# First four mask tiles of the first attention built ahead, and a ring of eight mask tiles

### What is the reference?

```python
N, IN, D, H, SLOPE = 4096, 512, 128, 4, 0.2
# layer 0
support = (inputs @ weight).reshape(N, H, D).transpose(1, 0, 2)
f1 = jnp.einsum('hnd,hdo->hn', support, weight_u)[:, None, :]
f2 = jnp.einsum('hnd,hdo->hn', support, weight_v)[:, :, None]
logits = f1 + f2
w = jnp.where(logits >= 0, logits, SLOPE * logits)
masked = w * adjacency[None]
mask = masked != 0
attn = jax.nn.softmax(jnp.where(mask, masked, -1e30), axis=-1) * mask
out = jnp.einsum('hij,hjd->hid', attn, support)
...
x = layernorm(x + out + bias + inputs @ proj_w + proj_b)
# layer 1
h = x @ edge_w
e = jnp.where(adj > 0, h @ h.T, -9e15)
output = adj * (softmax(x @ node_w, axis=0) * softmax(e, axis=1)) @ (x @ weight)
x = layernorm(x + output + bias)
```

### What was edited?

Four things are changed. (1) `front` makes, after the high halves of tiles 21 to 24, the signs of the first eight tiles of attention (four pairs); after the low halves of tiles 24 to 27 VectorE makes their edges, and after those of 24 and 25 also the first four mask tiles. (2) The ring has eight mask tiles in two allocations, `k.mask[0]` and `k.mask[1]`, and VectorE waits for tile t-8. (3) `attend0` starts with signs at q=2 and masks at q=1, and it finishes the open tiles 30 and 31 one after quad 2 and one after quad 3, where both were after quad 0. (4) To make room, the step from one part of `xs` to the next is 130 elements, not 132, some tiles are at other addresses, and two semaphores are merged into others.

```diff
--- before.py
+++ after.py
@@ -40,7 +40,7 @@
 NIC = N // IC
 IT = IC // P
 XW = DH + 1
-XP = DH + 4
+XP = DH + 2
 NQ = NT // 4
 EPS = 1e-5
 SHIFT = 40.0
@@ -60,6 +60,7 @@
 OPEN = 2
 CAST_STEP = 3
 NK = 4
+SIGNS_AT, EDGES_AT, MASKS_AT = (21, 22, 23, 24), (24, 25, 26, 27), (24, 25)
 KEYS = [[2 * (t - BEHIND), 2 * (t - BEHIND) + 1] if BEHIND <= t < BEHIND + 8 else
         [t - 1] if BEHIND + 8 <= t < NT - LATE else [] for t in range(NT - LATE)]
 KEYS.append(list(range(NT - LATE - 1, NT)))
@@ -169,8 +170,16 @@
     w_peak = m("w_peak", [P, 6], FP32, 4)
     w_scale = m("w_scale", [P, 6], FP32, 4)
     assert m.at <= nc.sbuf_usable_end, m.at
-    assert m.at <= k.attend_at + 25 * 1024, m.at
-    den = nc.alloc_sbuf_tensor_at("den16", [P, H, NT, 4], F16, offset=k.attend_at + 25 * 1024)
+    attend = Map(nc, k.attend_at + 2 * IC * 4)
+    k.sign = [attend("sign0", [P, 2, 2, IC], BF16, 2), None]
+    k.part = attend("part", [P, 2, IT, XW], FP32, 4)
+    k.mask = [None, attend("mask1", [P, 4, 2, IC], BF16, 2)]
+    k.mask[0] = attend("mask0", [P, 4, 2, IC], BF16, 2)
+    assert m.at <= attend.at, m.at
+    k.sign[1] = attend("sign1", [P, 2, 2, IC], BF16, 2)
+    den = attend("den16", [P, H, NT, 4], F16, 2)
+    k.y_at = (nc.sbuf_usable_end - IT * D * 4) // 32 * 32
+    assert attend.at <= k.y_at, (attend.at, k.y_at)
     m = Map(nc, aT_at)
     rows = m("rows", [P, NR, 2, D], F16, 2)
     w0T = m("w0T", [P, H, D], FP32, 4)
@@ -207,9 +216,9 @@
     aT_in = sem("p0_aT_in")
     scaled, x_high, x_low, mm, y_done, s_hi, s_lo, f_ps, f_done = (sem("p0_" + n) for n in (
         "scaled", "x_high", "x_low", "mm", "y_done", "s_hi", "s_lo", "f_ps", "f_done"))
-    steps, local_done, g_out, arg_done, e_done, fac_done, f2_ps, f2_sb, f2_out, l1_local, l1_out = (
+    steps, local_done, g_out, arg_done, e_done, fac_done, f2_ps, f2_sb, f2_out = (
         sem("p0_" + n) for n in ("steps", "local_done", "g_out", "arg_done", "e_done", "fac_done",
-                                 "f2_ps", "f2_sb", "f2_out", "l1_local", "l1_out"))
+                                 "f2_ps", "f2_sb", "f2_out"))
 
     x_t = x.rearrange("(t p) d -> p t d", p=P)
     y_t = y0_dram.rearrange("(t p) d -> p t d", p=P)
@@ -257,6 +266,7 @@
 
     k.open_high, k.open_low, k.open_den = high, low, denominators
     k.all_low, k.open_done = s_lo, sem("p0_open_done")
+    first_sign, first_made = sem("p0_first_sign"), sem("p0_first_made")
 
     with nc.Block() as block:
 
@@ -311,7 +321,7 @@
                     "i p -> (i p)").partition_broadcast(P)).then_inc(k.f2_in[h], 16)
             for q in range(NQ):
                 if q == NQ // 2:
-                    sp.wait_ge(l1_local, 2)
+                    sp.wait_ge(local_done, 3)
                 turn_quad(q)
             sp.wait_ge(aT_in, NT // 4 * 16)
             for i, n in enumerate((NT - LATE, LATE)):
@@ -342,8 +352,8 @@
                     pool.wait_ge(mm, NT + CAST_STEP * i)
                 nc.gpsimd.dma_start(bf_dram[0:IC, i * N // NK:(i + 1) * N // NK],
                                     adj[0:IC, i * N // NK:(i + 1) * N // NK]).then_inc(k.cast[0][i], 16)
-            pool.wait_ge(l1_local, 2)
-            nc.gpsimd.partition_all_reduce(l1_max, l1_peak, P, RMAX).then_inc(l1_out, 1)
+            pool.wait_ge(local_done, 3)
+            nc.gpsimd.partition_all_reduce(l1_max, l1_peak, P, RMAX).then_inc(g_out, 1)
 
         @block.tensor
         def _(pe):
@@ -545,6 +555,14 @@
                 if t == STORED_BY:
                     act.wait_ge(y_stored[1], LATE * 16)
                 high(act, t)
+                if t in SIGNS_AT:
+                    pair = SIGNS_AT.index(t)
+                    if pair == 0:
+                        act.wait_ge(k.f2_in[0], 16)
+                    for j in range(2):
+                        last = nc.scalar.activation(k.sign[pair // 2][:, pair % 2, j, :], k.f2b[:, 0, :], ACT.Sign,
+                                                    bias=f12[:, 0, 2 * pair + j:2 * pair + j + 1])
+                    last.then_inc(first_sign, 1)
 
         @block.vector
         def _(dve):
@@ -709,14 +727,32 @@
                     i = (t - 3) // 4
                     dve.wait_ge(l1_in, 32)
                     nc.vector.tensor_reduce(out=l1_peak[:, i:i + 1], in_=w_sb[:, i, :], axis=AX.X,
-                                            op=ALU.max, apply_absolute_value=True).then_inc(l1_local, 1)
+                                            op=ALU.max, apply_absolute_value=True).then_inc(local_done, 1)
                 if t == 16:
-                    dve.wait_ge(l1_out, 1)
+                    dve.wait_ge(g_out, 2)
                     power_of_two(link, small[:, 16:18], l1_max, PEAK)
                     link(lambda v: v.reciprocal(small[:, 18:20], small[:, 16:18]))
                     link(lambda v: v.tensor_scalar(k.inv_e2, k.inv_e2, k.inv_e2, None, ALU.mult))
                 if t % 8 == 7:
                     denominators(dve, t - 7)
+                if t in EDGES_AT:
+                    pair = EDGES_AT.index(t)
+                    if pair == 0:
+                        dve.wait_ge(aT_in, NT // 4 * 16)
+                    dve.wait_ge(first_sign, pair + 1)
+                    both = flat(k.sign[pair // 2][:, pair % 2, :, :])
+                    nc.vector.tensor_tensor(out=both, in0=both, in1=flat(k.aT[:, 2 * pair:2 * pair + 2, :]),
+                                            op=ALU.mult).then_inc(first_made, 1)
+                if t in MASKS_AT:
+                    pair = MASKS_AT.index(t)
+                    dve.wait_ge(first_made, 2 * pair + 1)
+                    for j in range(2):
+                        for br, op in ((0, ALU.max), (1, ALU.min)):
+                            last = nc.vector.tensor_scalar(
+                                k.mask[0][:, 2 * pair + j, br, :], k.sign[0][:, pair, j, :], 0.0,
+                                k.qm[:, br, 0, 2 * pair + j:2 * pair + j + 1], op, ALU.mult)
+                    last.then_inc(first_made, 1)
+            dve.wait_ge(first_made, len(EDGES_AT) + len(MASKS_AT))
 
 
 def power_of_two(link, out, peak, room):
@@ -760,11 +796,8 @@
     aT = k.aT
     f2b = k.f2b
     m.at += 2 * IC * 4
-    part = m("part", [P, 2, IT, XW], FP32, 4)
-    sign = m("sign", [P, 4, 2, IC], BF16, 2)
-    mask = m("mask", [P, 4, 2, IC], BF16, 2)
-    assert m.at <= k.attend_at + 25 * 1024, m.at
-    k.y_at = m.at = (nc.sbuf_usable_end - IT * D * 4) // 32 * 32
+    part, sign, mask = k.part, k.sign, k.mask
+    m.at = k.y_at
     y = m("y", [P, IT, D], FP32, 4)
     assert m.at <= nc.sbuf_usable_end, m.at
 
@@ -807,7 +840,7 @@
 
 
 
-    SIGN0, EDGE0, MASK0, FREE0, Y0 = 17, 2, 7, 4, 1
+    SIGN0, EDGE0, MASK0, FREE0, Y0 = 17, 2, 7, 8, 1
 
     y0_r = y0_dram.rearrange("(c i p) d -> p c i d", i=IT, p=P)
     x1_r = x1_dram.rearrange("(c i p) d -> p c i d", i=IT, p=P)
@@ -994,7 +1027,7 @@
                             br, it = i // IT, i % IT
                             begin = first and t4 == 0 and pt == 0 and i % 3 == 0
                             end = last_quad and t4 == 3 and pt == 1
-                            op = nc.tensor.matmul(slot(h % 2, i), mask[:, t4, br, it * P:(it + 1) * P],
+                            op = nc.tensor.matmul(slot(h % 2, i), mask[q % 2][:, t4, br, it * P:(it + 1) * P],
                                                   xs[:, h, bass.ds(q * 4 + t4, 1), br, pt, 0:XW].rearrange(
                                                       "p a n -> p (a n)"),
                                                   start=begin, stop=end, skip_group_check=True)
@@ -1017,7 +1050,7 @@
 
         @block.scalar
         def _(act):
-            act.sem_inc(s["sign_done"], SIGN0)
+            act.sem_inc(s["sign_done"], SIGN0 + 4)
 
             def signs(c, h, q):
 
@@ -1025,7 +1058,7 @@
 
                     act.wait_ge(s["mask_done"], ((c * H + h) * NP + q * 2 + u - 3) * 2 + MASK0)
                     for j in range(2):
-                        last = nc.scalar.activation(sign[:, q % 2 * 2 + u, j, :], f2b[:, h % 2, :], ACT.Sign,
+                        last = nc.scalar.activation(sign[q % 2][:, u, j, :], f2b[:, h % 2, :], ACT.Sign,
                                                     bias=k.f12[:, h, bass.ds(q * 4 + 2 * u + j, 1)])
                     last.then_inc(s["sign_done"], 1)
 
@@ -1044,10 +1077,10 @@
                     pc, ph = (c, h - 1) if h else (prev, H - 1)
                     act.wait_ge(f2_in[h % 2], (c * 2 + h // 2) * 16 + 16)
                     for q in range(NQ):
-                        signs(c, h, q)
-                        if (c, h, q) == (0, 0, 0):
-                            for t in range(NT - OPEN, NT):
-                                k.open_high(act, t)
+                        if (c, h, q) > (0, 0, 1):
+                            signs(c, h, q)
+                        if c == h == 0 and 2 <= q < 2 + OPEN:
+                            k.open_high(act, NT - OPEN + q - 2)
```

(29 more changed lines are left out.)

### Where does the old version spend its time?

The page is one execution under the profiler, slowest core; times in us unless marked ns, Lnnn a source line. Parts: engine busy times, 40 slices in busy tenths (PEclk is TensorE's granted clock), DMA queues, the critical chain, the costliest instruction groups (busy, mean ns, idle before and its releaser), DMA issues. The chain is left out here.

```text
span 2423.0 us, 57899 instructions
## 1 busy us (share of the span) xinstructions
PE 2366.5 (98%) x23701; PEld 1627.1 (67%) x23701; DVE 1635.6 (68%) x4514; ACT 1446.7 (60%) x2520; POOL 260.0 (11%) x337
## 2 busy tenths in 40 slices
PE   6998999999999999999999899999999999999999
PEld 3544999999999999999644454545545444444444
DVE  6688999999999999999764233333333344445553
ACT  3357788888888888889532344444444444544552
POOL 0000000000000000000000111111121112222331
PEclk9999999999999999999999999999999999999999
DMA  8795263636373737343353265656666677889995
GB/s 227 182 152 111 46 115 80 115 80 115 81 115 82 118 81 115 81 80 111 84 116 77 83 148 134 143 142 145 154 163 158 173 169 186 198 208 215 226 241 137
DMA packets 630954, 326.30 MB, mean 135 GB/s; under 512 B 475800, under 2 KB 572832, under 8 KB 628640
## 3 DMA queue, kind: packets, MB, share of 16 engines
q1 hardware_dynamic: 609552, 280.65, 49.8%
q0 software_dynamic: 16896, 33.56, 8.5%
q10 hardware_dynamic: 4240, 8.39, 1.1%
HBM read 182.46 MB, written 91.29 MB: 113 GB/s over the span
## 5 line engine op out<-in xcount | busy, mean ns | idle before, releaser
L997 PE MATMUL bank<-xs,mask 128*128 128x129 f16 x16384 | 943.4, 220 | 13.7 <-DVE mask L1098 11.6
L997 PEld LDWEIGHTS bank<-xs,mask 128*128 128x128 bf16 x16384 | 931.4, 98 | 26.1 <-DVE mask L1098 23.2
L1028 ACT ACTIVATE sign<-f2b,f 128x512 bf16<-128x512 f32 x1024 | 671.8, 722 | 152.4 <-DVE mask L1098 147.6
L1603 PE MATMUL bank<-v,pT 128*128 128x512 f16 x3072 | 688.3, 379 | 0.0
L1098 DVE TENSOR_SCALAR mask<-sign,qm 128x512 bf16<-128x512 bf16 x2048 | 599.8, 346 | 7.3 <-PE bank L997 0.6
L1603 PEld LDWEIGHTS bank<-v,pT 128*128 128x128 f16 x3072 | 300.2, 98 | 332.2
L1576 PE MATMUL bank<-hT 128*128 128x512 f16 (+3 forms) x1728 | 365.4, 361 | 2.3 <-PEq L1198 2.3
L1088 DVE TENSOR_TENSOR sign<-sign,aT 128x1024 bf16<-128x1024 bf16 x512 | 349.8, 683 | 6.7 <-ACT sign L1028 6.7
L1638 ACT ACTIVATE e_row<-bank 128x512 f32<-128x512 f32 (+2 forms) x136 | 76.0, 559 | 462.2 <-DVE cmax L1706 462.2
L1706 DVE CUSTOM_DVE_ANT_0 pr<-bank,neg 128x512 f32<-128x512 f32 (+3 forms) x144 | 93.0, 646 | 373.6 <-PE bank L1576 373.3
L1576 PEld LDWEIGHTS bank<-hT 128*128 128x128 f16 x1728 | 165.6, 98 | 180.6 <-issue 2.8
(11 more groups left out here) (162 smaller groups left out, 1450.5 us busy)
## 6 DMA issues: line engine op xcount, KB each, us to landing
adj_scratch<-in_adj_dram POOLq DMA_DIRECT2D x32, 1024.0 KB, 10.4
neg<-adj_scratch SPq DMA_DIRECT2D x256, 128.0 KB, 2.6
e_scratch<-e_col SPq DMA_DIRECT2D x112, 256.0 KB, 2.4
pr<-e_scratch SPq DMA_DIRECT2D x15, 1024.0 KB, 5.8
y_scratch<-x_in SPq DMA_DIRECT2D x32, 256.0 KB, 3.0
f2b<-f_scratch SPq DMA_DIRECT2D x32, 256.0 KB, 3.2
y<-y_scratch SPq DMA_DIRECT2D x8, 1024.0 KB, 11.9
x_scratch<-y SPq DMA_DIRECT2D x8, 1024.0 KB, 4.8
```

The lines of the kernel that those rows point to most:

```text
L997: op = nc.tensor.matmul(slot(h % 2, i), mask[:, t4, br, it * P:(it + 1) * P], xs[:, h, bass.ds(q * 4 + t4, 1), br, pt, 0:XW].rearrange("p ...
L1028: last = nc.scalar.activation(sign[:, q % 2 * 2 + u, j, :], f2b[:, h % 2, :], ACT.Sign, bias=k.f12[:, h, bass.ds(q * 4 + 2 * u + j, 1)])
L1603: last = nc.tensor.matmul(bank[6 + t % 2][:], pT[:, g // 2, a, g % 2 * 4 + j, :], v[:, b, g * 4 + j, :], start=(g == 0 and j == 0 and a == b),
```

### How fast was the old version?

| | |
|---|---|
| median of 3 runs | 2426.4 us (2424.16 to 2427.02) |
| profiled execution | 2424.76 us, span 2423.0 us, granted TensorE clock 0.994 |
| busy over the span | PE 98%, DVE 68%, ACT 60%, POOL 11% |
| last product of the support stage ends | 222.46 us |
| VectorE's last low half in `front` ends | 221.68 us |
| first product of the first attention starts | 225.75 us |
| last product of the first attention starts | 1179.4 us |
| L997 PE MATMUL, 16384 products | 943.4 us busy, 13.7 us idle before them |
| L1098 DVE masks, 2048 | 599.8 us busy, 346 ns mean |
| L1088 DVE edges, 512 | 349.8 us busy, 683 ns mean |

### What happened to the run time?

The kernel now needs 0.87% less time.

| | before | after |
|---|---|---|
| median | 2426.43 us (6 runs, 2424.16 to 2427.02) | 2404.15 us (6 runs, 2400.64 to 2406.31) |
| profiled execution | 2424.76 us, span 2423.0 | 2403.17 us, span 2401.4 |
| granted TensorE clock | 0.994 | 0.994 |
| products of the first attention | 943.4 us busy | 931.6 us busy |

The ratio after to before is 0.9913, 95% interval 0.9903 to 0.9922: 22.3 us faster by the medians. The forecast was 2409 with a range of 2401 to 2420.

What follows compares the result with a forecast made beforehand. In the first attention TensorE and VectorE were taken as almost equally loaded, with VectorE's bunched work overrunning a four-tile lead. 2426.4 - 11 (ring) - 6.5 (opening) = 2408.9; predicted 2409 us, range 2401 to 2420.

Steps and rivals of the forecast that it cites:

- The ring: First attention: eight mask tiles instead of four carry VectorE's bunched work around heads 0 and 1, winning 11 us together.
- the term for the last chunk: Last chunk of the first attention: the deeper ring wins 2.5 us, against 1.4 us for each of six chunks.
- TensorE's own chunk: First attention: TensorE free-running does 1009 products in 57 us, so a chunk of 128 tiles takes 115.7 us.
- The price of building ahead: Support stage's end: edges and masks cost VectorE about 4.7 us; it ends near 226, TensorE waits about 4 us.
- The gap before tile 16: Opening of the first attention: the open low halves cost one further gap of 1 to 2 us.
- The opening: Start of the first attention: about 6.5 us lost in place of 13, so 6.5 us won.
- the four masks that lie ready: Start of the first attention: four masks lie ready after the change; their edges and masks cost VectorE about 4.7 us.
- The strongest way to a slower kernel: xs's 260-byte step or new mask addresses slow each of 16384 products by 2 ns: 33 us, giving 2442; chance slower 0.05.

### Why was the prediction right, and where its terms were off?

**The main cause.** The time from TensorE's last product of the support stage to its first of the second layer, here called the attention stretch, fell from 957.5 to 936.6 us. Of these 20.9 us the ring of eight mask tiles gives 13.2: with the ring alone, and the opening as before, the stretch is 944.4 us (2413.4 us in all). The new opening gives the other 7.7. The forecast's two terms were 11 and 6.5, in the same order. The remaining 0.6 us of the spans' difference is where the support stage happened to end. All these stretches are read from one trace of each kernel. The two halves are not independent: the new opening with a ring of four takes 953.3 us, a gain of only 4.2.

**The ring: forecast 11 us, measured 13.2.** The forecast said that VectorE and TensorE need nearly the same time for a chunk of the first attention, that VectorE's extra work is bunched around heads 0 and 1 (the dense stretch, from the end of head 0 to the start of head 1), and that a lead of four tiles doesn't carry it over. This was right, and was shown in three ways. With only the ring put back to four the period of a chunk went from 116.1 back to 117.7 us, at unchanged addresses, and the kernel took 2423.2 us. With a ring of four and 1.5 us of VectorE work a chunk taken out of the dense stretch it fell to 116.2; with 1.6 us taken out of heads 2 and 3 it stayed at 117.7. And six tiles gave the same 116.1 as eight.

What was mis-sized is the term for the last chunk. By the starts of TensorE's products, the ring alone gave 8.8 us in chunks 1 to 6 (1.8 in the first of them, 1.4 in each other), where six times 1.4 were forecast; nothing in chunk 0, which has no finished chunk to normalize and is 0.3 us longer; and 4.6 us in the last chunk, where 2.5 were forecast. In the last chunk the loss before was spread over three heads: heads 1, 2 and 3 took 30.3, 30.4 and 32.0 us, with the ring of eight 29.0, 29.0 and 30.0. VectorE's timeline before shows other work there, in heads 2 and 3:

```profile
1133.17 0.74 DVE L908 SCALAR_TENSOR_TENSOR w_parts<-w_sb,small,w_parts 128x512 f16<-128x512 f32 x1
...
1153.99 0.68 DVE L878 TENSOR_TENSOR y<-part,y 128x512 f32<-128x512 f32 x1
1154.60 0.68 DVE L1115 SCALAR_TENSOR_TENSOR x_rows<-x_in,x_rows 128x512 f16<-128x512 f32 x1
```

Four such weight instructions and four for rows of x, about 0.7 us each, prepare the second layer: a second bunch beside the one that the forecast counted. That this bunch is the cause is read from the timeline; no run took it out. With a ring of six the last head took 31.8 us, with eight 30.0, so there the deeper ring is still worth something.

The forecast also took 115.7 us for TensorE's own chunk from 1009 products in 57 us. Such a window counts some four products that started before it: 1005 start in it. Without a wait a chunk takes 116.2 us in the changed kernel (four heads of 29.05), so TensorE now runs at its own rate.

**The price of building ahead: right.** The forecast had VectorE end the support stage near 226 us and TensorE wait about 4 us. It ended at 225.25 and TensorE waited 3.91. In that stage VectorE had 0.43 us of slack a tile, and four edges and four masks went into its last tiles; no engine starts the next stage before the last is through.

**The gap before tile 16: wrong.** One further gap of 1 to 2 us was forecast there, and none came. In its place TensorE's first tiles ran slower: after 3.91 us of idle time the granted clock was 0.62 (so partly the 1.2 GHz level) from 226 to 230 us, which cost 1.6 us in all and let VectorE reach tile 16 in time. VectorE wrote that tile's mask here:

```profile
240.47 0.72 DVE L1131 TENSOR_SCALAR mask<-sign,qm 128x512 bf16<-128x512 bf16 x2
```

At full rate from 225.73 TensorE would have been through with the sixteen tiles before it at 240.2, and the mask was ready at 241.2; so without the slow clock a gap of about 1 us would have come (an estimate from these rows). The size was right, then, but it was lost another way. The Trainium skill, page "TensorE: Matmul & The Clock Gate", section "What's actually happening", says that idleness halves the array's clock, that sustained work restores it, and that the place of the change varies from run to run since the chip's watch isn't tied to the kernel's start. The runs here agree: after the same 3.29 us of idle time the clock was 1.00 over the next four microseconds in the kernel with nothing built ahead, and 0.50 from 226 to 230 us in the one with the old opening and the ring of eight.

**The opening: forecast 6.5 us, measured 7.7.** Counted by products up to 262 us it is 7.4: 611 of them after and 467 before, at 17.7 a microsecond 34.5 and 26.4 us of work in 40.2 and 39.5 us since the end of the support stage, so 5.7 us lost in place of 13.1. (The 7.7 is against the kernel with the ring alone, whose chunk 0 takes 0.3 us longer than before.) The forecast's own terms, a wait of 4 us and a gap of 1 to 2, add up to 5 to 6 us lost; it wrote 6.5, and so forecast about 1 us too little gain.

**Which part of the opening.** The forecast gave the gain to the four masks that lie ready, less their price. The runs say otherwise. With the open tiles finished one after quad 2 and one after quad 3, and nothing built ahead, the attention stretch is 937.7 us; with masks, edges and signs built ahead as well it is 936.6. So what is built ahead brings 1.1 us of the 7.7, as VectorE does the same edges and masks only earlier, and everything behind them starts later: VectorE ends the support stage 3.4 us after TensorE with them, where before it ended 0.8 us ahead, and the first attention product comes 3.91 us after TensorE's last of the support stage with them and 3.29 without. The move of the open tiles brings 6.6; the runs' medians, 2413.4 us with the old opening and 2407.0 with the open tiles moved, differ by 6.4. The share of what is built ahead is small against what the clock does: in the changed kernel the slow clock cost 1.6 us, and with nothing built ahead the clock stayed at 1.00, so 1.1 us is not a firm figure. Both open tiles at once after quad 0 meant 4.2 us of ScalarE and then 4.2 us of VectorE work with no mask in reserve. Whether it is the later place or the split in two that counts was not taken apart.

**The strongest way to a slower kernel did not come about.** The forecast named a slower product through the 260-byte step of `xs` or the new addresses. TensorE still shows 1009 products in 57 us. Looked at more closely, a head in which nothing waits takes 29.04 to 29.05 us in all seven traces with the new layout and 29.01 in the one of the kernel before: 0.1%, about 1 us in 32 heads. Whether the layout does that stays open.

**Reading the loss.** The rows of idle time hid most of it. From 500 to 1000 us the products alone, before and then after, show:

```profile
500.00:1000.00 500.00, 498.90 (x8697) 492.79 (x8696) 1.00 0.53 100
```

```profile
500.00:1000.00 500.00, 500.00 (x8818) 500.00 (x8816) 1.00 0.52 102
```

Busy time differs by 1.1 us, but 121 products, 6.8 us of work at full rate, were missing. A product is shown for 220 ns and the next starts 56 ns later, so a wait shorter than the difference leaves no idle time. The Trainium skill, page "Perfetto Trace Analysis", section "Identifying the Most-Contended Engine", says of matmul busy share that it is no good measure of nearness to the limit; the busy share here, 99.8% with 121 products missing, agrees. Its next section, "Optimization Strategy", reads repeating gaps on the engine that should be saturated as a possible lack of buffers; the ring of four against those of six and eight, 117.7 against 116.1 us a chunk, agrees.

### What carries over to other kernels?

Where two engines need the same time on average, read the consumer's rate in short windows and the producer's drawn-out groups of instructions, not the idle time; if the losses sit at the same place of every period, compare the bunch of extra work with the lead that the ring allows. The ring has only to cover the bunch (six tiles here gave the steady rate of eight, but not in the last head, where more work was bunched), or the bunch can be thinned; work taken off the producer elsewhere gives nothing. Before building the first tiles ahead in the stage before, see whether the engine that builds them has the slack there: here it held up the stage's end and gave about 1 us, while moving the large leftover pieces behind the first tiles gave 6.6. And measure a gain at the engine that sets the time: with the ring of eight, VectorE's first reciprocal comes two tiles earlier in TensorE's sequence (after 2891 products, before 2923), and a time read at it counts 1.8 us that TensorE has not gained.

### What did the runs show of the hardware?

The same idle time in front of the first products did not always bring the low clock: after 3.29 us of idle the granted clock was 1.00 from 223 to 227 us with nothing built ahead, and 0.50 from 226 to 230 us with the old opening and the ring of eight. At 0.50 the first 48 products took 5.4 us there; in the kernel before, at 1.00, they took 3.1.

The support stage, the same instructions in pairs of these kernels, ended between 219.5 and 224.0 us. The end goes with the clock early in the program: the two traces that ended earliest, at 219.5 and 219.7, had a granted clock of 1.00 from 20 to 60 us; the other six had 0.87 to 0.91 there and ended between 221.8 and 224.0.
